# Moving one small product ahead of two others in an attention and expert layer: another PSUM bank, an earlier sum, another order of the top-k rounds and of the first weight loads

## The chip, the cores and the metric

The kernel runs on one core of a Trainium2 chip. The metric is the device time of one execution in microseconds (us). Three executions of the kernel before took 2006.5, 2013.35 and 2014.13 us, median 2013.35 us. One further execution, the profiled one, is where all rows of this document come from.

## What is computed

32 images pass through one layer. In the reference's words, cut to what matters:

```python
h = patches(x) @ W_embed + b_embed + pos_embed      # 196 patch tokens an image
h = concat([h, txt], axis=1)                        # + 128 text tokens: 324 tokens of width 256
xn = layernorm(h)
q, k, v = (einsum('bshd,hde->bshe', heads(xn), W) for W in (Wq, Wk, Wv))   # 8 heads of 32
scores = einsum('bnhd,bmhd->bhnm', q, k) * D        # D: causal decay gamma_h ** (n - m)
ret = groupnorm(einsum('bhnm,bmhd->bnhd', scores, v)) * gn_w + gn_b
gated = xn @ W1
h = h + (gated * sigmoid(gated) + ret) @ W2
xn2 = layernorm(h)
probs = softmax(xn2 @ gate_w.T)                     # 8 experts
g, m = top_k(probs.transpose(0, 2, 1), 81)          # each expert takes 81 tokens an image
out = h + scatter_add(m, g * (gelu(xn2[m] @ w1[e]) @ w2[e]))   # 256 -> 1024 -> 256
```

## The kernel before

**Two streams of work.** The attention part goes image by image. Images are taken in nine groups of 2, 4, 4, 4, 4, 4, 4, 4 and 2 (`SIZES`). Once a group is through attention and its 81 tokens for each expert are chosen, the eight experts run over the chosen tokens of the whole group: 324 columns for four images. Experts of one group run between the attention steps of a later group. Nothing decides at run time: `plan()` writes one list of steps, and each engine (PE for matmuls, DVE, ACT, POOL, and the SP queue for loads and stores) walks through the same list and issues what is its own part of each step, in that order. Engines meet only at semaphores. So a PE matmul whose semaphore is late holds back all matmuls that are written behind it.

**The steps of an image** (`("attn", i, p)`), with their lines in the profile:
- p = 0: patch embedding (PE L610). `norm1`: first norm, on DVE the rows L1020 to L1036 and then L1042, which gives `xh`; on POOL, in the same step, `decay_keys` (L1401), which multiplies `xh` by the decay and gives `kt`.
- p = 1: transposes of `xh` (PE L619) into banks 0 and 1 of the PSUM tensor `pa`; ACT L915 and DVE L1117 split them into two halves `xT` (shown as x2T in the profile, the same memory), DVE L1119 makes `kT`.
- p = 2: the product q (PE L644), banks 0 and 1; DVE L1124 reads it out.
- p = 3: the gate product (PE L653), banks 0 and 1; ACT L925 takes its tanh, DVE L1127 makes `s2`, POOL L1387 scales it.
- p = 4: the state product `kt` times `xh` (PE L663), into bank 0; DVE L1132 and L1137 make `sbd` from it.
- p = 5, 6: scores (PE L673), masked by DVE L1102. p = 7: the retention (PE L683 and L688). p = 8: value projection (L701) and group norm. p = 9: transposes (L619 from `sq`) and DVE L1165, which makes `oT`. p = 10: the product with W2 (PE L711, "mix"), banks 2 and 3.
- `post`: DVE L1182 and L1185 add the mix to `h` (this is the layer's sum), then L1011 and L1015 take its statistics. `norm2`: second norm on DVE, ends with L1042, which gives `xs`.
- p = 11: transposes of `xs` (PE L619 from `xs`), banks 2 and 3. p = 12: the router (L719).

**The overlap of two images.** After the mix of image i come p = 1 to 4 of image i+1, and among them `post`, `norm2`, p = 11 and 12 of image i. I call this stretch, from the mix of image i to its router, front i+1; there are 31 fronts with two images in them. It is the stretch that the change is about. `GAP` gives each attention step a number of gap units ahead of it, and `plan()` deals out the expert steps over these units: `mm1` (PE L811, six matmuls; two of them make a pair that ACT L949, L957 and DVE L1281, L1285 turn into the next operand), `mm2` (L833, twelve matmuls), `gather` (PE L791, DVE L1272) and `back` (PE L844). Images 0 to 2 have no expert work to lie between.

**Top-k.** Eleven rounds (`choose`, DVE L1231 to L1234, three passes over 331 values) find the 81 largest. `QUICK` and `CALM` say at which steps how many rounds stand: `CALM` for groups 2 to 7, spread over the first and the second image of the following group. At the second image of these groups the chosen indices go to POOL, which fetches the tokens of two experts with eight indirect loads (L1417), in the list right ahead of `norm1`.

**Start.** ACT's queue issues the loads of W_embed (six, L881 to L884), then of gate, gn_w, gn_b and Wv, Wq, Wk (15), then W1 and W2. The first matmuls fold Wq and Wk (PE L629). The weights' two half-precision parts are made by ACT L920 and DVE L1093 within p = 1 of image 0.

## Time and profile before

| what | value |
|---|---|
| median of three executions | 2013.35 us (2006.5 to 2014.13) |
| profiled execution: its own time | 2005.79 us |
| its span, first to last instruction | 2004.0 us |
| PE busy | 1703.2 us (85%) |
| DVE busy | 1320.9 us (66%) |
| ACT busy | 811.8 us (41%) |
| POOL busy | 768.8 us (38%) |
| granted TensorE clock, mean over the span | 0.928 of full |

Busy time of an engine is a mean over all stages. A row of the timeline reads: start in us from the span's start, duration of the row, engine, line, operation, output <- inputs, shapes, count of instructions; in brackets the idle time of the engine ahead of it and what ended that. Rows of equal instructions that follow each other are merged. The granted clock has two levels here, 1.00 (2.4 GHz) and 0.50 (1.2 GHz).

### The profile page before, as it was taken

The numbers are of one execution on the slowest core, as the hardware profiler recorded it, in microseconds if no ns is written. First come the engines' busy times: TensorE is split into PE (matmuls) and PEld (weight loads), VectorE is DVE, ScalarE is ACT, GpSimd is POOL, SyncE is SP. The second block draws the span as 40 slices with busy tenths as digits, with TensorE's granted clock in tenths as the row PEclk, the third lists the DMA queues.
The fourth block names the chain that finished last, engine by engine and source line by source line (L and its number), as shares of the span: only waits on it lengthen the run. The fifth ranks groups of instructions, "written<-read, shape, count | busy, mean of one in ns | idle before, by whom it ended". The sixth has DMA issues, their size and how long they took to land. (4 is left out here: it accounts for less than half of the span.)

```text
span 2004.0 us, 37994 instructions
## 1 busy us (share of the span) xinstructions
PE 1703.2 (85%) x15037; PEld 1334.3 (67%) x15037; DVE 1320.9 (66%) x3275; ACT 811.8 (41%) x1502; POOL 768.8 (38%) x598
## 2 busy tenths in 40 slices
PE   3666777677989999899989999999989999789887
PEld 2554666566766777677776777777767777566576
DVE  3667677886667766776678667876687666744432
ACT  0221243343444444344444444444434444345464
POOL 0100232125442354326442554236433643355354
PEclk8666887778999999999999999999999999899999
DMA  9765487558776787668767887788777876355575
GB/s 130 167 140 92 73 171 175 148 111 202 157 160 128 162 173 167 119 125 175 164 149 153 154 174 165 149 161 156 164 141 136 178 165 161 94 155 160 147 223 153
DMA packets 215467, 304.60 MB, mean 152 GB/s; under 512 B 60643, under 2 KB 189883, under 8 KB 196859
## 3 DMA queue, kind: packets, MB, share of 16 engines
q1 hardware_dynamic: 139186, 123.86, 38.1%
q10 hardware_dynamic: 20552, 135.65, 19.7%
q0 software_dynamic: 55552, 42.68, 12.9%
q8 instruction: 119, 1.95, 0.4%
q14 instruction: 58, 0.47, 0.1%
HBM read 242.52 MB, written 59.41 MB: 151 GB/s over the span
## 5 line engine op out<-in xcount | busy, mean ns | idle before, releaser
L811 PE MATMUL pf<-xin,wr 128*128 128x324 f16 (+1 forms) x3456 | 490.4, 289 | 75.9 <-ACT h1f L949 60.1
L1432 POOL DMA_INDIRECT out_dram<-y,slout x200 | 354.7, 1773 | 466.2 <-ACT y L977 365.0
L833 PE MATMUL pf<-h,wr 128*128 128x324 f16 (+1 forms) x3456 | 469.6, 293 | 0.0
L811 PEld LDWEIGHTS pf<-xin,wr 128*128 128x128 f16 x3456 | 316.0, 99 | 202.1 <-ACT h1f L949 68.1
L949 ACT ACTIVATE h1f<-pf,wsc 128x324 f32<-128x324 f32 (+1 forms) x576 | 279.8, 498 | 326.1 <-PE pf L811 308.5
L833 PEld LDWEIGHTS pf<-h,wr 128*128 128x128 f16 x3456 | 320.9, 100 | 115.3 <-issue 3.3
L1285 DVE SCALAR_TENSOR_TENSOR h<-h1f,wsc,h 128x648 f16<-128x648 f32 (+1 forms) x288 | 246.2, 865 | 224.4 <-ACT h L957 220.6
L1417 POOL DMA_INDIRECT xg<-x_split,idx x256 | 279.0, 1090 | 274.9 <-DVE idx L1257 143.3
L610 PE MATMUL pa<-we,xt 128*98 128x256 f32 x768 | 176.7, 387 | 0.3 <-ACT xt L908 0.3
L966 ACT COPY yT<-pf 128x324 f32<-128x324 f32 (+1 forms) x144 | 55.4, 400 | 288.6 <-PE pf L833 288.0
L957 ACT ACTIVATE h<-h1f,wsc 128x648 f16<-128x648 f32 (+1 forms) x216 | 167.5, 775 | 7.0
L610 PEld LDWEIGHTS pa<-we,xt 128*98 128x98 f32 x768 | 166.5, 245 | 3.3 <-issue 0.6
L1387 POOL TENSOR_SCALAR s<-s,undo,gn 128x324 f32<-128x324 f32 x64 | 44.6, 790 | 216.4 <-DVE s L1127 202.6
L1102 DVE TENSOR_TENSOR sc<-pa,cst 98x784 f32<-98x784 f32 (+1 forms) x96 | 98.4, 1053 | 38.7 <-PE pa L673 33.0
L928 ACT COPY rT<-pa 128x648 f32<-128x648 f32 x32 | 22.4, 699 | 232.2 <-PE pa L688 232.2
L711 PE MATMUL pa<-w2g,oT 128*98 128x256 f32 (+1 forms) x384 | 96.6, 405 | 21.4 <-DVE oT L1165 21.4
L711 PEld LDWEIGHTS pa<-w2g,oT 128*98 128x98 f32 (+1 forms) x384 | 70.0, 186 | 41.0 <-DVE oT L1165 23.3
L1401 POOL TENSOR_TENSOR kt<-xh,cst 98x512 f32<-98x512 f32 x32 | 42.2, 1320 | 132.3 <-DVE xh L1042 124.8
L1150 DVE TENSOR_REDUCE ss<-sq 128x16 f32<-128x512 f32 x64 | 32.2, 543 | 89.1 <-ACT sq L933 89.1
L653 PE MATMUL pa<-x2T,aw 128*128 128x324 f16 x384 | 67.5, 332 | 15.1 <-DVE qT L1124 15.1
L1392 POOL TENSOR_TENSOR xhl<-xs,xhl 128x768 f16<-128x768 f32 x32 | 67.1, 2096 | 32.8 <-ACT xhl L940 25.6
L977 ACT ACTIVATE y<-pf,gs 128x256 f32<-128x256 f32 (+1 forms) x200 | 78.8, 460 | 0.7 <-PE pf L844 0.7
(146 smaller groups left out, 2261.9 us busy)
## 6 DMA issues: line engine op xcount, KB each, us to landing
wr<-w_split ACTq DMA_DIRECT2D x128, 1024.0 KB, 8.7
xt<-in_x_dram SPq DMA_DIRECT2D x160, 196.0 KB, 6.6
xt<-in_x_dram SPq DMA_DIRECT2D x96, 189.0 KB, 11.4
w_split<-wr SPq DMA_DIRECT2D x16, 1024.0 KB, 5.1
raw<-in_L_ffn_w_dram SPq DMA_DIRECT2D x22, 512.0 KB, 8.3
xe<-in_x_dram SPq DMA_DIRECT2D x32, 196.0 KB, 9.1
out_dram<-h SPq DMA_DIRECT2D x32, 196.0 KB
x_split<-xhl SPq DMA_DIRECT2D x32, 196.0 KB
```

Of the source, the lines that this page charges most:

```text
L610: last = pe.matmul(pa[0:HP, 0, D * c:D * (c + 1)], patches(xt, j, c), we[:, j, :], start=j == 0, stop=j == ES - 1)
L653: last = pe.matmul(pa[:, m, 0:S], aw[:, wp, AW + m, hf, :], xT[:, xp, hf, :], start=hf == 0 and k == 0, stop=hf == DH - 1 and k == 2)
L711: last = pe.matmul(pa[0:n, bank, o:o + D], oT[:, hf, t0:t0 + n], w2g[:, hf, :], start=hf == 0, stop=hf == DH - 1)
L811: last = pe.matmul(pf[:, m % 2, 0:n], wr[:, e % 2, 0, wp, o:o + P], xin[:, e % 2, hf, xp, 0:n], start=k == 0, stop=k == 5)
L833: last = pe.matmul(pf[:, 2 + dh, 0:n], wr[:, e % 2, 1, wp, o:o + P], hidden(e)[:, hp, f, :], start=k == 0, stop=k == 3 * FO - 1)
L949: act.activation(h1f[:, m // 2 % 2, m % 2, 0:n], pf[:, m % 2, 0:n], ACT.Gelu, scale=wsc[:, e % NE, 0:1])\
L957: act.activation(hidden(e)[:, 0, f - 1:f + 1, :], h1f[:, m // 2 % 2, :, 0:n], ACT.Copy, scale=wsc[:, e % NE, 1:2]).then_inc(c_hh, 1)
L977: act.activation(y[0:n, e % 2, c, :], pf[0:n, bank, o:o + D], ACT.Copy, scale=gs[0:n, group_of(e) % 2, e % NE, c:c + 1]).then_inc(c_y, 1)
L1102: return dve.tensor_tensor(dst, src, m, ALU.mult)
L1285: dve.scalar_tensor_tensor(hidden(e)[:, 1, f - 1:f + 1, :], pair, scale, hi, ALU.mult, ALU.subtract)\
L1417: pool.indirect_dma_start(out=xg[0:CAP, e % 2, s, :], out_offset=None, in_=scr_x[g % 3][0:SIZES[g] * S], in_offset=bass.IndirectOffsetOnAx ...
L1432: pool.indirect_dma_start(out=out_rows, out_offset=bass.IndirectOffsetOnAxis(ap=slout[0:n, g % 2, e % NE, c:c + 1], axis=0), in_=y[0:n, e ...
```

## The change

- The state product goes to bank 3 of `pa` instead of bank 0 and stands right behind p = 1, so the order is 1, 4, 2, 3. It no longer waits for `s2`; it waits for `kt`, as before, and for the sum of the image before (`c_h2`), which reads bank 3. The scores (p = 5) now wait for `s2`, and the transposes of p = 11 for `sbd` (`c_state`).
- `post` stands ahead of p = 1 of the next image (before: behind p = 2). `norm2` still follows p = 3, but p = 4 no longer stands between it and p = 11.
- Gap units: 6, 3, 4 and 1 ahead of p = 2, 3, 4 and 11 become 5, 4, 1 and 4.
- Top-k rounds: those at p = 10, p = 2 and `post` move to p = 2, p = 3 and `norm2`.
- Start: the six loads of W_embed come behind the 15 small ones. ACT's and DVE's splitting of the attention weights moves ahead of the first image's norm.

```diff
-GAP = {1: 1, 2: 6, 3: 3, 4: 4, 5: 3, 6: 5, 7: 4, 8: 3, 9: 6, 10: 3, 11: 1, 12: 3}
+GAP = {1: 1, 4: 1, 2: 5, 3: 4, 5: 3, 6: 5, 7: 4, 8: 3, 9: 6, 10: 3, 11: 4, 12: 3}
-CALM = ({"mask": 3, 8: 1, 10: 2, 2: 1, "post": 1}, {"mask": ROUNDS})
+CALM = ({"mask": 3, 8: 1, 2: 2, 3: 1, "norm2": 1}, {"mask": ROUNDS})
...
-        put(GAP[10], ("attn", i, 10), i, 10)
+        put(GAP[10], ("attn", i, 10))
+        put(0, ("post", i))
         if more:
             put(GAP[1], ("attn", i + 1, 1))
-            put(GAP[2], ("attn", i + 1, 2), i, 2)
-        put(0, ("post", i), i, "post")
-        if more:
-            put(GAP[3], ("attn", i + 1, 3))
+            for p in (4, 2, 3):
+                put(GAP[p], ("attn", i + 1, p), i, p)
         put(0, ("norm2", i), i, "norm2")
-        if more:
-            put(GAP[4], ("attn", i + 1, 4), i, 4)
-        elif g:
-            choose(i, 4)
         put(GAP[11], ("attn", i, 11))
...
                 def state(i):
                     pe.wait_ge(c_kt, i + 1)
-                    pe.wait_ge(c_s2, i + 1)
+                    if i:
+                        pe.wait_ge(c_h2, i)
...
-                            last = pe.matmul(pa[:, 0, o:o + P], kt[0:HP, c, P * hf:P * (hf + 1)],
+                            last = pe.matmul(pa[:, 3, o:o + P], kt[0:HP, c, P * hf:P * (hf + 1)],
...
                     elif p == 5:
                         pe.wait_ge(c_state, 2 * i + 1)
+                        pe.wait_ge(c_s2, i + 1)
...
                     elif p == 11:
                         pe.wait_ge(c_xs, i + 1)
+                        if i + 1 < B:
+                            pe.wait_ge(c_state, 2 * i + 3)
```

On PE, front 17 (the mix of image 16 is L711) reads in the program before, from the transposes of `xh` (`pa<-cst,xh`) on; `pa<-xh,kt` is the state product and `pa<-cst,xs` are the transposes of p = 11:

```order
L619 MATMUL pa<-cst,xh 128x128
L833 MATMUL pf<-h1,wr 128x324 x24
L644 MATMUL pa<-x2T,aw 128x324 x6
L833 MATMUL pf<-h1,wr 128x324 x24
L653 MATMUL pa<-x2T,aw 128x324 x12
L811 MATMUL pf<-xin,wr 128x324 x12
L844 MATMUL pf<-cst,yT 128x128 x4
L844 MATMUL pf<-cst,yT 68x128 x2
L663 MATMUL pa<-xh,kt 128x128 x4
L811 MATMUL pf<-xin,wr 128x324 x6
L619 MATMUL pa<-cst,xs 128x128 x6
```

The same place on PE in the changed program, whose lines are numbered a little lower (L614 for L619, L659 for L663, L639 for L644, L648 for L653):

```order
L614 MATMUL pa<-cst,xh 128x128
L659 MATMUL pa<-xh,kt 128x128 x4
L832 MATMUL pf<-h1,wr 128x324 x24
L639 MATMUL pa<-x2T,aw 128x324 x6
L832 MATMUL pf<-h1,wr 128x324 x24
L648 MATMUL pa<-x2T,aw 128x324 x12
L810 MATMUL pf<-xin,wr 128x324 x12
L843 MATMUL pf<-cst,yT 128x128 x4
L843 MATMUL pf<-cst,yT 68x128 x2
L810 MATMUL pf<-xin,wr 128x324 x6
L614 MATMUL pa<-cst,xs 128x128 x6
```

The state product moved from between the gate product and the transposes of `xs` to right behind the transposes of `xh`; the expert work stayed where it was.

On DVE, the same front before, from `xh` to `xs` (the nine small rows of each norm are left out between):

```order
L1042 TENSOR_SCALAR xh<-h,mv,rs 128x256 x3
L1281 TENSOR_SCALAR h1<-h1f,wsc 128x648
L1285 SCALAR_TENSOR_TENSOR h1<-h1f,wsc,h1 128x648 x2
L1272 COPY xin<-pf 128x648 x2
L1117 SCALAR_TENSOR_TENSOR x2T<-pa,x2T 128x648
L1119 TENSOR_TENSOR kT<-pa,cst 128x648
L1264 TENSOR_SCALAR slout<-slot 128x24
L1267 TENSOR_TENSOR gs<-slot,wsc 128x24
L1124 TENSOR_TENSOR qT<-pa,cst 128x648
L1182 TENSOR_TENSOR h2<-pa,h 98x512
L1185 TENSOR_TENSOR h2<-pa,h 128x256
L1011 BN_STATS st2<-h2 128x6 x3
```

And in the changed program (`h2<-pa,h` is the sum, `sbd` the reading of the state product):

```order
L1039 TENSOR_SCALAR xh<-h,mv,rs 128x256 x3
L1276 TENSOR_SCALAR h1<-h1f,wsc 128x648
L1280 SCALAR_TENSOR_TENSOR h1<-h1f,wsc,h1 128x648 x2
L1177 TENSOR_TENSOR h2<-pa,h 98x512
L1180 TENSOR_TENSOR h2<-pa,h 128x256
L1008 BN_STATS st2<-h2 128x6 x3
L1012 BN_AGGR mv2<-st2 128x2 x3
L1267 COPY xin<-pf 128x648 x2
L1114 SCALAR_TENSOR_TENSOR x2T<-pa,x2T 128x648
L1116 TENSOR_TENSOR kT<-pa,cst 128x648
L1127 TENSOR_TENSOR sbd<-pa,cst 128x512
L1132 TENSOR_TENSOR sbd<-sbd 128x2x128
```

The sum and its statistics now stand behind the expert rows of L1276 and L1280 and ahead of the gathered copies (L1267), `xT` and `kT`; `sbd` stands behind `kT`.

On POOL, the order is the same in both programs. In front 20 it reads, in the changed one (eight loads of the chosen tokens, three stores of an expert's result, then `kt`):

```order
L1413 DMA xg<-x_split1,idx 81x512 x8
L1428 DMA out_dram<-y,slout 10368x256 x3
L1397 TENSOR_TENSOR kt<-xh,cst 98x512
L1383 TENSOR_SCALAR s2<-s2,undo,gn 128x324 x2
```

Nothing moved here. What moved is who waits: in front 20 the changed PE has one step of expert work between the transposes of `xh` and the state product:

```order
L614 MATMUL pa<-cst,xh 128x128
L832 MATMUL pf<-h1,wr 128x324 x12
L659 MATMUL pa<-xh,kt 128x128 x4
L832 MATMUL pf<-h1,wr 128x324 x24
L639 MATMUL pa<-x2T,aw 128x324 x6
L832 MATMUL pf<-h1,wr 128x324 x12
L810 MATMUL pf<-xin,wr 128x324 x6
L648 MATMUL pa<-x2T,aw 128x324 x12
```

Before, six rows stood between the two, from L833 x36 to L811 x6, the q and gate products among them.

## Rows read from the trace of the kernel before

**Rows 1.** Waits of PE, 300 to 1900 us: who waited for whom, us in total, times, longest.

```profile
PE pa L619 <- DVE xs L1042: 33.0, 26, 3.8
PE pa L644 <- DVE kT L1119: 16.9, 7, 3.1
```

**Rows 2.** Timeline of PE, front 17.

```profile
954.10 0.75 PE L619 MATMUL pa<-cst,xh 98*128 98x98 f32 x6
...
958.17 0.98 PE L644 MATMUL pa<-x2T,aw 128*128 128x324 f16 x6
...
962.29 1.81 PE L653 MATMUL pa<-x2T,aw 128*128 128x324 f16 x12
...
966.25 1.06 PE L663 MATMUL pa<-xh,kt 98*128 98x128 f32 x8
967.15 0.99 PE L811 MATMUL pf<-xin,wr 128*128 128x324 f16 x6
969.06 0.87 PE L619 MATMUL pa<-cst,xs 128*128 128x128 f32 x6 [0.92 <-DVE xs L1042]
```

**Rows 3.** Timeline of DVE, front 17.

```profile
953.37 2.36 DVE L1285 SCALAR_TENSOR_TENSOR h<-h1f,wsc,h 128x648 f16<-128x648 f32 x2
...
957.21 0.81 DVE L1119 TENSOR_TENSOR kT<-pa,cst 128x648 f32<-128x648 f32 x1
...
959.94 0.68 DVE L1182 TENSOR_TENSOR h<-pa,h 98x512 f32<-98x512 f32 x1
960.54 0.41 DVE L1185 TENSOR_TENSOR h<-pa,h 128x256 f32<-128x256 f32 x1
...
962.10 0.31 DVE L1015 BATCH_NORM_AGGREGATE mv<-st 128x2 f32<-128x6 f32 x3
```

**Rows 4.** Timeline of POOL, fronts 12 and 20.

```profile
693.75 1.76 POOL L1401 TENSOR_TENSOR kt<-xh,cst 98x512 f32<-98x512 f32 x1
...
1111.92 1.44 POOL L1417 DMA_INDIRECT xg<-x_split,idx  x1 [24.61 <-DVE idx L1257]
...
1128.34 1.75 POOL L1401 TENSOR_TENSOR kt<-xh,cst 98x512 f32<-98x512 f32 x1
```

**Rows 5.** Timeline of PE, fronts 12 and 20.

```profile
683.10 0.73 PE L619 MATMUL pa<-cst,xh 98*128 98x98 f32 x6
...
1117.99 5.11 PE L833 MATMUL pf<-h,wr 128*128 128x324 f16 x36
...
1130.21 1.10 PE L663 MATMUL pa<-xh,kt 98*128 98x128 f32 x8
...
1133.47 0.88 PE L619 MATMUL pa<-cst,xs 128*128 128x128 f32 x6 [1.34 <-DVE xs L1042]
```

**Rows 6.** Timeline of DVE, front 20, the second norm's first row.

```profile
1128.85 1.42 DVE L1020 TENSOR_SCALAR va<-mv 128x3 f32<-128x3 f32 x1
```

**Rows 7.** Timeline of all engines, front 19: two top-k rounds, then q.

```profile
1064.09 0.49 DVE L1231 MAX8 top<-val 32x8 f32<-32x331 f32 x1
...
1065.67 0.49 DVE L1231 MAX8 top<-val 32x8 f32<-32x331 f32 x1
...
1069.66 0.98 PE L644 MATMUL pa<-x2T,aw 128*128 128x324 f16 x6 [3.08 <-DVE kT L1119]
```

**Rows 8.** Timeline of DVE and PE, image 0 and the last image.

```profile
42.90 1.27 DVE L1093 SCALAR_TENSOR_TENSOR aw<-h1f,attn_scale,aw 128x256 f16<-128x256 f32 x3
...
52.28 2.05 PE L663 MATMUL pa<-xh,kt 98*128 98x128 f32 x8 [1.84 <-DVE s L1127]
55.12 1.66 PE L673 MATMUL pa<-qT,kT 32*98 32x98 f32 x32 [0.78 <-DVE sbd L1132]
...
1794.53 0.88 PE L619 MATMUL pa<-cst,xs 128*128 128x128 f32 x6 [3.81 <-DVE xs L1042]
```

**Rows 9.** PE after a long wait in front 31, and the window behind it.

```profile
1743.29 0.34 PE L777 MATMUL pa<-cst,pack 32*81 32x32 f32 x1 [7.38 <-DVE pack L1244]
```

**Rows 10.** Window: us, busy (x) of PE, PEld, DVE, ACT, POOL, PEclk, DMA.

```profile
1743.30:1748.00 4.70, 4.70 (x21) 3.32 (x21) 0.74 (x1) 0.00 (x0) 0.00 (x0) 0.53 0.36 18
```

More of the change, by code:

```diff
@@ L125, in images_before @@
     return (n - half + 1) // 2
[L128 to L129 removed]
+QUICK = {"mask": 3, 8: 1, 4: 1, 2: 2, 3: 1, "norm2": ROUNDS}
+CALM = ({"mask": 3, 8: 1, 2: 2, 3: 1, "norm2": 1}, {"mask": ROUNDS})
 def calm(g):
@@ L171, in attention_steps @@
     put(0, ("norm1", 0))
-    for p in (1, 2, 3, 4):
+    for p in (1, 4, 2, 3):
         put(GAP[p], ("attn", 0, p))
@@ L876, in load_attention_weights @@
                 def load_attention_weights():
-                    rows = We.rearrange("(k j) e -> k j e", j=PATCH)
-                    two = slice(2 * PATCH, 3 * PATCH)
-                    for half in range(2):
-                        j, q = JH * half, EX + PATCH * half
-                        act.dma_start(we[CI * half:CI * (half + 1), :, :], rows[:, j:j + ES, :]).then_inc(d_we, 16)
-                        act.dma_start(we[EX:P, 2 * half:2 * half + 2, :], rows[0:P - EX, j + LEFT:j + JH, :])\
-                            .then_inc(d_we, 16)
-                        act.dma_start(we[q:q + PATCH, 4:6, :], rows[two, j + LEFT:j + JH, :]).then_inc(d_we, 16)
                     act.dma_start(small[0:DH * NE, :], gate.rearrange("e (h p) -> (e h) p", h=DH)).then_inc(d_weights, 16)
@@ L894, in load_attention_weights @@
                             act.dma_start(aw32[a, k, :, a], w.rearrange("(h r) d e -> r d h e", h=DH)[r]).then_inc(d_weights, 16)
+                    rows = We.rearrange("(k j) e -> k j e", j=PATCH)
+                    two = slice(2 * PATCH, 3 * PATCH)
+                    for half in range(2):
+                        j, q = JH * half, EX + PATCH * half
+                        act.dma_start(we[CI * half:CI * (half + 1), :, :], rows[:, j:j + ES, :]).then_inc(d_we, 16)
+                        act.dma_start(we[EX:P, 2 * half:2 * half + 2, :], rows[0:P - EX, j + LEFT:j + JH, :])\
+                            .then_inc(d_we, 16)
+                        act.dma_start(we[q:q + PATCH, 4:6, :], rows[two, j + LEFT:j + JH, :]).then_inc(d_we, 16)
                     for m in range(DH):
@@ L912, in attention @@
                         take_left(0)
+                        act.wait_ge(s_v, 7)
+                        for k, r in enumerate((RQ, RG, RG + 1)):
+                            j = min(k, AW)
+                            last = act.activation(aw[:, 0, k, :, :], aw32[:, r, :, :], ACT.Copy, scale=ascale[:, j:j + 1])
+                        last.then_inc(c_awhi, 1)
                     elif p == 1:
@@ L915, in attention @@
                         act.activation(xT[:, 0, :, :], pa[:, 0:2, 0:S], ACT.Copy, scale=XS).then_inc(c_xThi, 1)
-                        if i == 0:
-                            act.wait_ge(s_v, 7)
-                            for k, r in enumerate((RQ, RG, RG + 1)):
-                                j = min(k, AW)
-                                last = act.activation(aw[:, 0, k, :, :], aw32[:, r, :, :], ACT.Copy,
-                                                      scale=ascale[:, j:j + 1])
-                            last.then_inc(c_awhi, 1)
                     elif p == 3:
```

6 lines of the change are left out of this document (2 added, 4 removed).

## The prediction, made before the changed kernel ran

> **What bounds the kernel now.** I read the busy shares first: PE is busy 85% of the span, no other engine over 66%, so a step that moves costs or gives what it does to PE's idle time. Next the waits of PE alone, between 300 and 1900 us, where expert work lies beside attention. There PE waits 26 times, 33.0 us in all, for `xs` with the transposes of p = 11, and 7 times, 16.9 us in all, for `kT` with q [rows 1]. Third, the timelines of one front on PE, DVE and POOL, to see at what time each operand of the moved product is there. The fronts of the steady part, 9 to 28, follow three patterns: ten like front 17 (no top-k rounds), five like front 19 (11, 15, 19, 23, 27, with rounds) and five like front 20 (12, 16, 20, 24, 28, in which POOL fetches tokens).
>
> **The sum's basis.** I add to the profiled execution's own 2005.79 us and scale at the end by 2013.35/2005.79 to the median of the runs.
>
> **Ten fronts like 17.** The moved state product now needs two things early: `kt` and the sum. On DVE the splits of expert rows end at 953.37 + 2.36 = 955.73 us [rows 3]. They stay ahead of the sum, and the mix is over by then. The two adds take from 959.94 to 960.95, 1.01 us [rows 3], so the sum is there at 956.74. PE has done its transposes at 954.85 [rows 2] and now stands at the state product: a new stop of 1.9 us, for matmuls come one behind the other and all of the front is queued behind it. Then q: the whole `post` (959.94 to 962.41, 2.47 us [rows 3]) is pushed ahead of `kT`, which ended at 958.02; it now ends at about 960.5. PE wants q 0.9 us (state) and 3.4 us (two `mm2`) after 956.74, at 961.1. So q is not late; the cover is thin (0.6 us). Last, the second norm. The path gate product, tanh, `s2`, norm, `xs` takes from 962.29 to 969.06, 6.77 us, and nothing of it changes. PE's own work between is less by the state product, 966.25 to 967.15, 0.90 us [rows 2], so the stop at p = 11 grows from 0.92 to 1.82 us. Nothing is gained for this: the state product's result was not waited for here, nor does its reader `sbd` (1.1 us of DVE) free anything that PE waits for. Together 1.9 + 0.9 = 2.8 us a front, ten times: +28 us.
>
> **Five fronts like 19.** Here two rounds stood ahead of `kT`, each 1.58 us (1064.09 to 1065.67), and q waited 3.08 us [rows 7]. `post` takes their place: the stop at q goes (−3.1), the stop at the state product comes (+1.9). At p = 11 the cover loses 0.9 us, and one round now stands between `s2` and the norm, +1.6 us with nothing over it. Net +1.3 us, five times: +6 us.
>
> **Five fronts like 20.** This is the large term. In these fronts POOL has, ahead of `kt`, eight fetches and three stores, which begin at 1111.92 and last until `kt` starts at 1128.34; it ends at 1130.09 [rows 4]. PE is through the transposes of `xh` and begins the expert work behind them at 1117.99, and has, today, twelve microseconds of other work before the state product, which starts at 1130.21, without idle time but just behind `kt` [rows 5]. Front 12 is the same: `kt` ends at 695.51 [rows 4], the transposes at 683.83 [rows 5], 11.7 us before; in front 20 it is 12.1. POOL's list does not change, and what starts it is the index copy of DVE well ahead of the front. In the changed list only one `mm2` stands between the transposes and the state product, 1.65 us (a third of 5.11 [rows 5]). So PE stops for 11.9 (between the two) − 1.65 = 10.25 us, five times 51 us; all of q, gate and expert matmuls is queued behind. After such a stop the TensorE clock is low: after a wait of 7.38 us [rows 9] the next 4.7 us ran at 0.53 of the clock [rows 10], near the lower level (1.2 of 2.4 GHz), a loss of 2.2 us. I take 2.5 for the longer stop: +12 us. At p = 11 the cover loses 0.9 us (state) and 0.83 us (one `mm1`, half of an `mm2`, which now lies ahead of the gate product), and the stop there was 1.34 [rows 5]. Against that, the norm's first small row, stretched to 1.42 us beside POOL's `kt` [rows 6], is no longer beside it, −1. Net +0.7, +4 us. Together 13.4 a front: +67 us. Bounds of the stop: below 0.4 us, if POOL's spans were wrong and only the sum is waited for (the rival below); above 11.9 us, were the one `mm2` no cover.
>
> On the same row the Trainium skill, "GPSIMD Engine Reference", section "Specifications", says that POOL shares its SBUF interfaces with VectorE and contends with instructions that read two SBUF inputs. Were the stretched row ordinary variation instead, the five fronts would cost 1 us more each, 5 us in all.
>
> **The first nine fronts and image 0.** Image 0 gains: today it has gate, `s2`, state, `sbd` and scores one behind the other, from 52.28 to 55.12 [rows 8], 2.8 us that now go, and DVE's splitting of the attention weights (1.27 us [rows 8]) leaves the path between `kT` and q. −4. The six large loads now come behind 15 small ones in a busy DMA; I take 0 for this, between −1 and +2. In fronts 1 to 8 there is little or no expert work to lie over DVE, and `post` moves into the path mix to `kT`, where at most 2.47 us come in [rows 3], while the cover that it leaves (beside q) is not needed. Bounds 0 and 2.47 each; I take 1.5, between them, as part of `post` falls into time in which DVE waits for ACT anyway: +12. Net +8.
>
> **The last fronts.** Fronts 29 and 30 lose the cover of 0.9 us each; in the last image four `mm2` instead of one stand ahead of p = 11 and hide the 3.81 us stop [rows 8]; front 31 gains some 2 us, with more rounds ahead of the `pack` that PE waits 7.38 us for [rows 9]. −4.
>
> **The sum.** 28 + 6 + 67 + 8 − 4 = +105 us, 2111 us for a profiled execution, times 1.0038: 2118 us, 5% slower.
>
> **Rivals.**
> 1. *Slower, but `kt` is in time.* Spans of POOL are rough, and if `kt` were really written long before its row ends, the stop of 51 us, the clock's 12 us and the 4 us with it go, and the five stops for the sum (0.4 us, 2 us) come: 105 − 64 + 2 = 43, so 2057 us. Against it: today's state product starts 0.12 us behind `kt`'s end, DVE's row of 1.42 us lies just where `kt` is said to run, and the eight fetches are real work. 15%.
> 2. *Each short stop pulls the clock down as well.* The new 1.9 us and 1.8 us stops come twice a front. If each brought a stretch at the lower level and lost some 1.7 us (three quarters of the 2.2 above), the ten fronts would add 34 us: 2152 us. Against it: the 0.92 us stops of today are followed by transposes of 0.87 us, not twice that [rows 2]. For it, the Trainium skill, "TensorE: Matmul & The Clock Gate", section "HAM oscillation — how this bites in real kernels", tells of a kernel in which the wait of every tile brought the low clock back. 12%.
> 3. *Faster.* The state product fills idle time instead of making it. One place decides: whether `kt` and the sum are both there when PE has done the transposes of `xh`. If they are, in all fronts, the stops for q in the five fronts go (15.4 us, and at most 8.5 of clock behind them at 1.7 each, as in rival 2), image 0 and the last fronts give 10, 34 us in all with nothing against them: (2006 − 34) × 1.0038, 1980 us. It pays from the point at which DVE's splits end ahead of the mix; they end 0.9 us behind the transposes [rows 2, 3]. 5%.
> 4. *The change doesn't do what it says*, for PE never meets the state product early because expert steps still lie between. In the order of front 17 it stands right behind the transposes. About 0; with mixed cases (some stops partly hidden, near 2085 us) 5%.
>
> **Chances.** My forecast 63%, with 2090 to 2145 us as its own range (early fronts, clock). Slower by over 0.5%, which is about what a measurement can tell from no change: 63 + 15 + 12 + 5 less a few points for what I overlook, 92%; within 0.5% 3%; faster 5%. The range must reach toward both slower rivals: 2070 to 2152 us.
>
> **What would show it.** In the changed profile: the state product with an idle time of some 10 us ahead of it, released by POOL's `kt`, in five fronts 210 to 230 us apart; in ten others some 1.9 us, released by DVE's sum; stops for `xs` grown to about 1.8 us, over 3 in the fronts with rounds; no stop of 3 us at q; PEclk at 0.5 just behind the five long stops; scores of image 0 about 4 us earlier. I am wrong if the state product starts without idle time in front 20, if `kt` ends much earlier than 12 us behind the transposes, or if the time is below 2060 us.

## The result, and the profile after

The changed kernel takes 2158.62 us (median of four executions, 2157.72 to 2162.79), the kernel before, beside it on the same chip, 2009.92 us (2004.1 to 2014.13). The ratio is 1.0754 with a 95% interval of 1.0728 to 1.0781: 7.5% slower. The prediction had the sign, but its 2118 us were 41 us too few and its upper end of 2152 us lies 7 us below the median.

The page of the changed kernel, the busy times and the granted clock in 40 slices:

```profile
span 2156.2 us, 38025 instructions
PE 1749.9 (81%) x15037; PEld 1368.1 (63%) x15037; DVE 1321.5 (61%) x3275; ACT 811.7 (38%) x1502; POOL 766.3 (36%) x598
PEclk8676878888998999989999899999998999989999
```

The span grows from 2004.0 to 2156.2 us, by 152.2. No other engine has more work: DVE 1321.5 us against 1320.9, ACT 811.7 against 811.8, POOL 766.3 against 768.8. PE runs the same 15,037 matmuls, but is busy 1749.9 us instead of 1703.2. So two things are to be explained, not one: **46.7 us of busy time** (the same matmuls, more slowly) and, as span less busy time went from 300.8 to 406.3 us, **105.5 us of idle time**. This split is the most useful thing on the page, and any reader can make it with two subtractions.

Where the two lie is seen when the span is cut at the first transpose of `xh` of each image, and the pieces are added up by the prediction's three patterns. All in us, after less before:

| fronts | forecast | measured | idle | busy |
|---|---|---|---|---|
| ten like 17 (plain) | +28 | +43.9 | +32.5 | +11.4 |
| five like 19 (with rounds) | +6 | +23.2 | +4.0 | +19.2 |
| five like 20 (with fetches) | +67 | +75.4 | +59.2 | +16.3 |
| all else | +4 | +9.7 | +9.8 | −0.2 |

The idle time first. Waits of PE between 300 and 2050 us (who waited for whom, us in total, times, longest):

```profile
PE pa L614 <- DVE xs L1039: 69.7, 27, 9.1
PE pf L810 <- ACT h1f L946: 54.4, 44, 4.3
PE pa L659 <- POOL kt L1397: 53.3, 6, 10.3
PE pa L659 <- DVE h L1180: 30.4, 16, 2.0
```

L659 is the state product at its new place. In [rows 1] it does not appear; now it stops 53.3 us for POOL's `kt` and 30.4 us for DVE's sum. The wait for `xs` has more than doubled from [rows 1]. The wait of q for `kT` is gone (0.3 us in all).

Front 17 on PE (the same place as [rows 2]), then front 20 (as [rows 5]):

```profile
1020.34 0.75 PE L614 MATMUL pa<-cst,xh 98*128 98x98 f32 x6
1023.05 1.13 PE L659 MATMUL pa<-xh,kt 98*128 98x128 f32 x8 [1.96 <-DVE h L1180]
1024.02 3.46 PE L832 MATMUL pf<-h,wr 128*128 128x324 f16 x24
1027.32 0.99 PE L639 MATMUL pa<-x2T,aw 128*128 128x324 f16 x6
...
1038.21 0.87 PE L614 MATMUL pa<-cst,xs 128*128 128x128 f32 x6 [1.81 <-DVE xs L1039]
...
1193.32 1.81 PE L832 MATMUL pf<-h,wr 128*128 128x324 f16 x12
1205.46 2.08 PE L659 MATMUL pa<-xh,kt 98*128 98x128 f32 x8 [10.33 <-POOL kt L1397]
1207.33 4.50 PE L832 MATMUL pf<-h,wr 128*128 128x324 f16 x24
...
1221.99 0.88 PE L614 MATMUL pa<-cst,xs 128*128 128x128 f32 x6 [2.07 <-DVE xs L1039]
```

The stops have the sizes forecast for them: 1.96 us for the sum, 10.33 us for `kt`, 1.81 and 2.07 us for `xs` (0.92 and 1.34 before), no stop of q. What DVE did ahead of the stop for the sum is as in [rows 3], but for the sum's new place, and POOL's work ahead of `kt` is as in [rows 4]. Here are DVE in front 17 and POOL in front 20:

```profile
1019.61 2.37 DVE L1280 SCALAR_TENSOR_TENSOR h<-h1f,wsc,h 128x648 f16<-128x648 f32 x2
1021.89 0.68 DVE L1177 TENSOR_TENSOR h<-pa,h 98x512 f32<-98x512 f32 x1
1022.49 0.41 DVE L1180 TENSOR_TENSOR h<-pa,h 128x256 f32<-128x256 f32 x1
```

```profile
1187.25 1.43 POOL L1413 DMA_INDIRECT xg<-x_split,idx  x1 [25.86 <-DVE idx L1252]
...
1202.53 1.80 POOL L1428 DMA_INDIRECT out_dram<-y,slout  x1 [0.30 <-issue]
1203.66 1.75 POOL L1397 TENSOR_TENSOR kt<-xh,cst 98x512 f32<-98x512 f32 x1
```

Now the busy time. In front 17 the state product takes 1.13 us behind its stop. In front 19, with the same stop, it takes 2.05 us:

```profile
1137.91 2.05 PE L659 MATMUL pa<-xh,kt 98*128 98x128 f32 x8 [1.96 <-DVE h L1180]
1139.75 4.16 PE L832 MATMUL pf<-h,wr 128*128 128x324 f16 x24
...
1155.72 0.88 PE L614 MATMUL pa<-cst,xs 128*128 128x128 f32 x6 [2.89 <-DVE xs L1039]
1156.43 1.82 PE L810 MATMUL pf<-xin,wr 128*128 128x324 f16 x12
```

And in front 15 the transposes and expert matmuls behind the `xs` stop take almost twice their usual 0.88 and 1.82 us as well:

```profile
909.92 1.54 PE L614 MATMUL pa<-cst,xs 128*128 128x128 f32 x6 [2.89 <-DVE xs L1039]
911.25 3.45 PE L810 MATMUL pf<-xin,wr 128*128 128x324 f16 x12
914.49 2.57 PE L715 MATMUL pa<-gateT,x2T 128*128 128x8 f32 x12
```

Twice the time for the same matmuls is the lower clock level. A state product of this length stands behind the 1.95 us stop in eight of the fifteen fronts that have it (9, 11, 15, 19, 22, 23, 26, 27), slow transposes of `xs` in fronts 11, 15 and 27, slow expert matmuls right behind the state product in 21 and 25. Behind the five stops of 10.1 to 10.3 us it is slow every time (2.07 to 2.08 us). The mean granted clock between 500 and 1750 us says the same, 0.98 before and 0.94 after (the same stretch of time, in which the changed kernel gets less far; columns: window, its us, busy (x) of PE, PEld, DVE, ACT, POOL, PEclk, DMA, GB/s). Before:

```profile
500.00:1750.00 1250.00, 1156.16 (x10191) 894.20 (x10191) 878.53 (x2192) 545.68 (x993) 532.91 (x409) 0.98 0.74 154
```

After:

```profile
500.00:1750.00 1250.00, 1073.04 (x9169) 828.41 (x9162) 784.24 (x1924) 482.25 (x879) 478.02 (x371) 0.94 0.67 137
```

### The profile page after: what moved, and what is told of

Same layout as the page of the kernel before. It is cut to its first block and busy times, and to the rows that moved or that the text cites. A ratio compares the mean times of both kernels' runs of the same rounds, so it can differ in the third digit from the quotient of the medians.

```text
span 2156.2 us, 38025 instructions
## 1 busy us (share of the span) xinstructions
PE 1749.9 (81%) x15037; PEld 1368.1 (63%) x15037; DVE 1321.5 (61%) x3275; ACT 811.7 (38%) x1502; POOL 766.3 (36%) x598
## 3 DMA queue, kind: packets, MB, share of 16 engines
q8 instruction: 119, 1.95, 0.4%
## 5 line engine op out<-in xcount | busy, mean ns | idle before, releaser
L810 PE MATMUL pf<-xin,wr 128*128 128x324 f16 (+1 forms) x3456 | 504.7, 295 | 79.0 <-ACT h1f L946 63.4
L832 PE MATMUL pf<-h,wr 128*128 128x324 f16 (+1 forms) x3456 | 479.8, 296 | 0.0
L810 PEld LDWEIGHTS pf<-xin,wr 128*128 128x128 f16 x3456 | 321.8, 101 | 211.9 <-ACT h1f L946 72.0
L1280 DVE SCALAR_TENSOR_TENSOR h<-h1f,wsc,h 128x648 f16<-128x648 f32 (+1 forms) x288 | 248.9, 874 | 254.7 <-ACT h L954 250.9
L832 PEld LDWEIGHTS pf<-h,wr 128*128 128x128 f16 x3456 | 325.7, 101 | 121.1 <-issue 3.4
L659 PE MATMUL pa<-xh,kt 98*128 98x128 f32 x256 | 49.9, 356 | 88.8 <-POOL kt L1397 57.4
L614 PE MATMUL pa<-cst,xs 128*128 128x128 f32 x192 | 35.3, 333 | 89.3 <-DVE xs L1039 89.3
L659 PEld LDWEIGHTS pa<-xh,kt 98*128 98x128 f32 x256 | 43.2, 255 | 94.9 <-POOL kt L1397 60.6
L1122 DVE SCALAR_TENSOR_TENSOR s<-oT,pa 128x648 f32<-128x648 f32 x32 | 26.5, 829 | 105.4 <-ACT oT L922 105.4
L614 PEld LDWEIGHTS pa<-cst,xs 128*128 128x128 f32 x192 | 26.1, 169 | 99.9 <-DVE xs L1039 99.8
```

The source lines that it names most:

```text
L614: last = pe.transpose(dst[:, bank + hf, t0:t0 + n], src[0:n, c, P * hf:P * (hf + 1)], ident[0:n, 0:n])
L659: last = pe.matmul(pa[:, 3, o:o + P], kt[0:HP, c, P * hf:P * (hf + 1)], xh[0:HP, c, P * hf:P * (hf + 1)], start=True, stop=True)
L810: last = pe.matmul(pf[:, m % 2, 0:n], wr[:, e % 2, 0, wp, o:o + P], xin[:, e % 2, hf, xp, 0:n], start=k == 0, stop=k == 5)
L832: last = pe.matmul(pf[:, 2 + dh, 0:n], wr[:, e % 2, 1, wp, o:o + P], hidden(e)[:, hp, f, :], start=k == 0, stop=k == 3 * FO - 1)
L1280: dve.scalar_tensor_tensor(hidden(e)[:, 1, f - 1:f + 1, :], pair, scale, hi, ALU.mult, ALU.subtract)\
```

## The experiments

In the tables "idle" is the span less PE's busy time, and the busy time is given without the useless matmuls where a kernel has some. Each ratio is against the kernel before on the same chip. Two kernels of the table mostly ran on different chips, on which the median of the kernel before lies between 2004.07 and 2009.92 us, and executions of one kernel spread by up to 18 us (1996.29 to 2014.46 for the kernel before on one chip); span, busy and idle time are those of one execution each. So differences of a few us between two rows say little.

| kernel | median us | ratio, 95% interval | span | PE busy | idle |
|---|---|---|---|---|---|
| before | 2009.92 | 1 | 2004.0 | 1703.2 | 300.8 |
| after | 2158.62 | 1.0754 (1.0728 to 1.0781) | 2156.2 | 1749.9 | 406.3 |
| e1_kt_first | 2110.13 | 1.0516 (1.0476 to 1.0557) | 2104.6 | 1745.0 | 359.6 |
| e2_filled | 2122.88 | 1.0571 (1.0530 to 1.0613) | 2122.5 | 1717.0 | 323.1 |
| e3_post_only | 2060.09 | 1.0281 (1.0237 to 1.0325) | 2055.2 | 1721.5 | 333.7 |
| e4_start_only | 2005.11 | 1.0011 (0.9986 to 1.0036) | 2003.1 | 1707.5 | 295.6 |
| e5_later_state | 2072.73 | 1.0335 (1.0311 to 1.0359) | 2071.3 | 1731.4 | 339.9 |
| e6_before_rounds | 1999.98 | 0.9968 (0.9952 to 0.9985) | 2002.9 | 1702.4 | 300.5 |
| e7_before_kt_first | 2018.40 | 1.0069 (1.0050 to 1.0089) | 2010.0 | 1705.4 | 304.6 |
| e8_later_rounds | 2048.87 | 1.0211 (1.0184 to 1.0238) | 2047.4 | 1704.9 | 342.5 |
| e9_round_only | 2127.83 | 1.0603 (1.0571 to 1.0636) | 2129.1 | 1727.3 | 401.8 |
| e10_fill_short | 2140.18 | 1.0664 (1.0635 to 1.0693) | 2135.5 | 1731.5 | 373.1 |
| e11_rounds_b | 1981.99 | 0.9872 (0.9849 to 0.9896) | 1979.7 | 1692.1 | 287.6 |
| e12_rounds_c | 1993.22 | 0.9927 (0.9904 to 0.9949) | 1991.1 | 1699.0 | 292.1 |
| e13_fill_long | 2152.00 | 1.0733 (1.0689 to 1.0777) | 2148.4 | 1745.1 | 351.6 |
| e14_all | 2065.47 | 1.0296 (1.0254 to 1.0337) | 2062.5 | 1703.5 | 317.8 |

The busy time alone, again without the useless matmuls, by fronts:

| kernel | ten plain | five with rounds | five with fetches | fronts 1 to 8 |
|---|---|---|---|---|
| before | 499.8 | 252.4 | 252.2 | 309.7 |
| after | 511.2 | 271.6 | 268.5 | 306.8 |
| e1_kt_first | 512.6 | 279.2 | 255.3 | 307.3 |
| e2_filled | 502.3 | 255.7 | 255.6 | 314.8 |
| e5_later_state | 506.7 | 270.4 | 261.2 | 305.9 |
| e8_later_rounds | 505.8 | 246.8 | 254.8 | 307.1 |
| e9_round_only | 506.4 | 254.0 | 265.6 | 309.1 |
| e10_fill_short | 500.4 | 252.6 | 274.5 | 312.0 |
| e13_fill_long | 514.9 | 273.1 | 261.7 | 309.0 |
| e14_all | 502.7 | 245.2 | 256.7 | 312.0 |

The last column shows how far such a figure moves by itself: e1, e2, e9, e10, e13 and e14 edit nothing in fronts 1 to 8 of the changed kernel, and PE's busy time there lies between 306.8 and 314.8 us.

### The long stops: POOL's list

e1_kt_first is the changed kernel with the eight fetches of a calm group (one of those whose rounds follow `CALM`) held back until `kt` is written:

```diff
...
+                late = []
                 for step in steps:
...
                         decay_keys(step[1])
+                        for g in late:
+                            fetch(NE * g)
+                            fetch(NE * g + 1)
+                        late = []
+                    elif step[0] == "index" and calm(step[1]):
+                        late.append(step[1])
```

> The changed kernel with one edit on POOL: in the groups whose indices come at their second image, the eight fetches wait until kt of the next image is written. Theory A (the state product's stop for kt is real, 10.3 us in five fronts, with low clock behind it): kt is there about 1 us behind xh, only the stop for the sum stays (about 0.4 us), so 5 x 10 us plus 5 x 2 to 4 us of clock go: 2159 minus 60 to 72, about 2093 us. Rival B (POOL's row for kt ends late but PE waits for something else): no change, 2159 us. Rival C (the late fetches delay the expert work by as much): 2130 to 2160 us, with a new PE wait at the transposes of the fetched tokens.

48.5 us less than the changed kernel, less than the 60 to 72 us of Theory A. Front 20, PE and then POOL:

```profile
1177.96 1.13 PE L659 MATMUL pa<-xh,kt 98*128 98x128 f32 x8 [1.28 <-DVE h L1180]
```

```profile
1174.10 1.29 POOL L1397 TENSOR_TENSOR kt<-xh,cst 98x512 f32<-98x512 f32 x1 [2.13 <-DVE xh L1039]
1175.58 1.45 POOL L1413 DMA_INDIRECT xg<-x_split,idx  x1 [0.20 <-issue]
```

`kt` is ready before the sum, and the long stop is gone. So it was POOL's order that held it back, nothing in `kt` itself. Idle time fell by 46.7 us: the stop for the sum that is left in these fronts is 1.28 us, not 0.4. Busy time fell by 4.9 us only, but by 13.2 in the five fronts whose stop was shortened: there the state product takes 1.13 us behind the short stop, where it took 2.08 behind the long one. In the five fronts with rounds, whose stops are the same as in the changed kernel, it rose by 7.6 us, and there the transposes of `xs` are slow in all five fronts instead of three. Why the clock was lower there, these runs don't show.

e7_before_kt_first makes the same edit in the kernel before:

> The kernel before, with only the eight fetches behind kt on POOL. Theory A (in the fronts like 20 the second norm was stretched because POOL's kt ran beside it): the stop for xs there falls from 1.3 to 0.9 or below, 2 to 5 us in all, 0.998 of before, not to be told from no change or just so. Rival B: POOL's other work comes later and delays the experts' gathers, slower by 0.2 to 0.5%.

It is 0.7% slower, more than Rival B gave. The wait for `xs` fell from 26.3 to 23.7 us between 500 and 1850 us, as the norm no longer runs beside `kt`, but 6.1 us of waits of the scores for the router's reading on DVE came. These waits are too few to explain a median of 12 us more; the rest stays open. With the state product at its late place `kt` was in time anyway.

### Is the busy time the stops' doing? Filling them

e2_filled puts useless matmuls of operands that are on chip anyway ahead of the state product in fronts 9 to 28, 34 in a short stop and 180 in a long one. They write to a bank of `pf` in which nothing stands to be read, and change no data:

```diff
+                def fill(i):
+                    if not 9 <= i <= 28:
+                        return
+                    e = next(s[1] for s in steps[steps.index(("attn", i, 4)):] if s[0] == "mm2")
+                    pe.wait_ge(c_y, pieces(e))
+                    for _ in range(180 if i % 4 == 0 else 34):
+                        pe.matmul(pf[:, 3, 0:P], ident16[:, :], ident16[:, :], start=True, stop=True)
+
                 def state(i):
+                    fill(i)
...
```

> The changed kernel with useless matmuls added on PE right ahead of the state product in fronts 9 to 28: 34 of 128x128 in half precision (about 1.9 us) in fifteen fronts, 180 (about 10 us) in the five fronts with the late kt, into a PSUM bank that nothing uses then. The result's data are unchanged. Theory A (the 35 us by which the prediction fell short are lost clock: after the stops PE runs at the lower level): no idle time is left in the stop, the stop is as long, but matmuls behind it run at the full level; time falls by 25 to 40 us, to about 2125 us, and the other matmuls' busy time falls back to that of the kernel before. Rival B (the missing time is not clock but more idle time elsewhere): the same 2159 us or more.

35.7 us faster than the changed kernel, though it does 82.4 us of extra work:

```profile
L658 PE MATMUL pf<-ident 128*128 128x128 f16 x1410 | 82.4, 219 | 2.5 <-issue 2.5
```

The useless matmuls only fill the idle time of the stops: it fell by 83.2 us, and they take 82.4. The other waits stayed within 1 us: `xs` is still waited for 45.2 us between 500 and 1850 us, exactly as in the changed kernel. What is left is the clock, and the busy time of the real matmuls says so: 1717.0 us against 1749.9, 32.9 less. e10_fill_short fills only the fifteen short stops, e13_fill_long only the five long ones.

> The changed kernel with 34 useless matmuls put ahead of the state product in the fifteen fronts where it stops 1.95 us for the sum, and none in the five fronts behind the fetches. They take the place of the stop and change no data. Theory A (the short stops carry most of the clock loss): low-clock time between 500 and 1750 us falls from 157 us to below 90, 25 to 30 us less than the changed kernel, about 2130 us, most of the 36 us that filling all twenty stops brought. Rival B (the five long stops carry it): only about 5 us less, 2153 us.

> The changed kernel with 180 useless matmuls put ahead of the state product in the five fronts where it stops for kt behind the fetches (fronts 12, 16, 20, 24, 28), and none in the fifteen others. Filling all twenty stops brought 36 us, filling the fifteen short ones 18.5 us. Theory A (the clock losses of the two kinds add up, each low stretch belongs to the stop ahead of it): about 17 us faster than the changed kernel, 2141 us, TensorE's busy time without the filler near 1735 us against 1749.9. Rival B (the five long stops cost their idle time alone, as when an earlier kt gave back only 4.9 us of busy time): about 5 us, 2153 us, busy time without the filler near 1745 us.

| filled | faster than after, us | busy time less, us |
|---|---|---|
| fifteen short stops (e10) | 18.4 | 18.4 |
| five long stops (e13) | 6.6 | 4.8 |
| both (e2) | 35.7 | 32.9 |

Taken whole, the two parts seem not to add up to the 32.9 us. Taken by kinds of fronts they do. In the fifteen fronts that e10 fills, busy time fell by 29.8 us (10.8 plain, 19.0 with rounds), as Theory A expected; 11.2 us of it were lost in places that e10 doesn't touch, 6.0 in the fronts with fetches and 5.2 in fronts 1 to 8. In the five fronts that e13 fills it fell by 6.8 us. Together that is 36.6 us, and e2, which fills all twenty, has 37.7 us less busy time in them. In time, e13 can't be told from the changed kernel, whose ratio of 1.0754 lies in its interval, so by its time Rival B is the nearer.

What five long stops cost in clock lies between 6.8 us (e13) and 18.9 us (e2 against e10, the same twenty fronts with and without the long fill), with 13.2 us in e1: about the 12 us of the prediction. The short stops carry the larger part, which the prediction had not. The fill is not perfect: in e13 the long stop's matmuls themselves stopped 1.17 us for the issue of more, while they ran in front 20:

```profile
1199.93 8.54 PE L658 MATMUL pf<-ident 128*128 128x128 f16 x150
1209.64 1.83 PE L658 MATMUL pf<-ident 128*128 128x128 f16 x30 [1.17 <-issue]
1211.31 1.11 PE L668 MATMUL pa<-xh,kt 98*128 98x128 f32 x8
```

### The round ahead of the second norm

In the fronts with rounds the change put one round between `s2` and the norm. e9_round_only takes it away (the last rounds come at `norm2` instead, the norm's step first):

```diff
-CALM = ({"mask": 3, 8: 1, 2: 2, 3: 1, "norm2": 1}, {"mask": ROUNDS})
+CALM = ({"mask": 3, 8: 1, 2: 2, "norm2": 2}, {"mask": ROUNDS})
```

> The changed kernel with one edit: in the fronts with top-k rounds the last two rounds come one step later and the norm one step earlier, so that xs is no longer behind two rounds on VectorE. Theory A (the short stops carry the clock loss: with the xs stop of 2.89 us gone from five fronts, the transposes and lg products behind it run at full clock too): about 5 us of idle time and some 15 to 20 us of TensorE's busy time less, 2135 us. Rival B (the clock loss hangs on the five long stops behind the fetches): the idle time alone goes, about 5 us, 2153 us, busy time as in the changed kernel (1749.9 us).

30.8 us less, more than Theory A gave. Front 19:

```profile
1141.42 0.88 PE L614 MATMUL pa<-cst,xs 128*128 128x128 f32 x6 [1.81 <-DVE xs L1039]
```

The stop shrank from 2.89 to 1.81 us, 5 × 1.08 = 5.4 us, and the whole kernel's idle time fell by 4.5. The busy time fell by 22.6 us, 17.6 of them in the five fronts themselves. One microsecond of waiting in five places, all behind another stop of 1.95 us, had cost three to four times its length there. The same edit on another basis gives the same answer below (e8).

Set beside e10, this says more. In the fronts with rounds the change had cost 19.2 us of busy time. Filling the first stop (the sum) and leaving the second at 2.89 us gave back 19.0 of it; shortening the second (`xs`) by 1.08 us and leaving the first gave back 17.6. Either is nearly all of it, so this loss belongs to the two stops together and can't be shared out between them.

### Which part of the change costs

e3_post_only is the kernel before with the sum moved ahead of p = 1, and the rounds placed as in the changed one (`CALM` below, and nearly so `QUICK`, which serves the first groups and is left out here). The state product stays at its late place:

```diff
-CALM = ({"mask": 3, 8: 1, 10: 2, 2: 1, "post": 1}, {"mask": ROUNDS})
+CALM = ({"mask": 3, 8: 1, 2: 2, 3: 1, "norm2": 1}, {"mask": ROUNDS})
...
-        put(GAP[10], ("attn", i, 10), i, 10)
+        put(GAP[10], ("attn", i, 10))
+        put(0, ("post", i))
...
-        put(0, ("post", i), i, "post")
-        if more:
-            put(GAP[3], ("attn", i + 1, 3))
+            put(GAP[3], ("attn", i + 1, 3), i, 3)
```

> The kernel before, with only the sum (post) moved ahead of p = 1 and the top-k rounds placed as in the changed kernel; the state product stays in bank 0 behind the gate product, the start is the old one. Theory A (the early sum costs by itself, since it delays kT, and the state product's 0.9 us no longer covers this): q waits some 2.3 us for kT in the ten plain fronts and about 0 to 2 in those with rounds; with clock losses 30 to 60 us over the kernel before: about 2055 us. Rival B (all of the loss is due to the early state product): 2010 us, within 0.5%.

2.8% slower, 56 us, as Theory A had it. The stop of the new kind is one of q for `kT`, which the sum has pushed back (a plain front):

```profile
977.00 0.98 PE L643 MATMUL pa<-x2T,aw 128*128 128x324 f16 x6 [2.39 <-DVE kT L1118]
```

So the earlier sum and the new place of the rounds cost a good third of the loss by themselves. In the ten plain fronts, where no round stands between the mix and the second norm, e3 already has 35.3 us of the 43.9. The earlier sum can't be had for nothing: whoever stands behind it, q or the state product, waits.

e4_start_only takes over the start's edits (the order of the loads and the early splitting of the weights):

> The kernel before, with only the edits at the start: the six loads of W_embed behind the small ones, and the attention weights split ahead of the first image's norm. Theory A: 1.3 us less between kT and q of image 0, nothing lost by the loads: 2008.6 against 2010 us, not to be told from no change. Rival B: the embedding waits for its weights: 1 to 3 us slower.

1.0011, an interval with 1 in it. In the changed kernel the scores of image 0 start at 51.16 us instead of 55.12 [rows 8], but the start's edits have no part in the result that could be measured.

e5_later_state is e1 with `GAP[4]` at 3 and `GAP[2]` at 3, so that the state product stands two gap units later, and e8_later_rounds is e5 with the rounds of e9:

```diff
-GAP = {1: 1, 4: 1, 2: 5, 3: 4, 5: 3, 6: 5, 7: 4, 8: 3, 9: 6, 10: 3, 11: 4, 12: 3}
+GAP = {1: 1, 4: 3, 2: 3, 3: 4, 5: 3, 6: 5, 7: 4, 8: 3, 9: 6, 10: 3, 11: 4, 12: 3}
```

> e1_kt_first with gap units 3 and 3 instead of 1 and 5 ahead of p = 4 and p = 2: one mm2 (1.65 us; two in the fronts like 20) now lies between the transposes of xh and the state product. Theory A (what the early sum costs is DVE time on the path mix to kT, so that a hidden stop comes back at the next step): the stop for the sum falls from 1.95 to 0.3 us, and q waits 1.3 to 1.4 us for kT instead of 0; net 0.3 us less in fifteen fronts, 1.3 us less in five, and part of the clock loss goes as the stops are split: 2110 minus 10 to 30, about 2090 us. Rival B (the state product's place is what costs): the stop goes and nothing takes its place, 15 x 1.9 + 5 x 1.3 = 35 us and the clock with it, about 2060 us.

> e5_later_state with the one round between s2 and the second norm moved behind the norm. Theory A: the stop for xs in the five fronts with rounds falls from 2.9 to 1.8 us (what the state product's 0.9 us covered before), 5 us, and about as much clock: about 2080 us if e5 is 2090. Rival B (the splits behind the norm are then late): no change against e5.

e5 is 37.4 us faster than e1, more than Theory A's 10 to 30 and less than Rival B's 50. It leaves, of the stops for the sum, 4.6 us in 15; in exchange q waits for `kT`:

```profile
PE pa L639 <- DVE kT L1116: 14.2, 15, 1.0
PE pa L659 <- DVE h L1180: 4.6, 15, 0.3
```

So a stop did come back at the next step, as Theory A said, but only 14.2 us for the 31.2 us by which the stops for the sum fell (35.8 in e1). Idle time is 19.7 us less than in e1 and busy time 13.6 less.

e8 brings the busy time from 1731.4 to 1704.9 us, the level of the kernel before, with no other change than the round ahead of the norm, and with no less idle time (342.5 us against 339.9): the `xs` stops shrank by 5.3 us, and the scores wait longer instead. In the five fronts with rounds busy time fell by 23.6 us. That is e9's finding again.

e14_all is the changed kernel with three remedies: the fetches behind `decay_keys` (e1), the rounds of e9, and 34 useless matmuls in each of the twenty stops for the sum.

> The changed kernel with three remedies together: the fetches behind decay_keys, so that kt is in time (alone: 48 us less), the later rounds and earlier norm in the fronts with rounds (alone: 31 us less), and 34 useless matmuls in place of the sum stop of 1.95 us in all twenty fronts (alone, in fifteen: 18.5 us less; in the five others now the same stop stands). Theory A (stops and the low clock behind them are the whole loss, and the remedies add up): 48 + 31 + 25 = 104 us less than 2158.6, about 2055 us, TensorE's busy time without the filler back near the 1703 us of the kernel before; what is left to the kernel before is the filler's own 41 us and some early fronts. Rival B (they overlap, since the xs stops and the sum stops drew the clock down together): some 85 us less, 2073 us. Rival C (part of the loss has nothing to do with the stops): busy time without the filler stays above 1715 us.

93 us faster than the changed kernel, between the 104 of Theory A and the 85 of Rival B. The real matmuls are busy 1703.5 us, those of the kernel before 1703.2. What is left between the spans, 2062.5 − 2004.0 = 58.5 us, is the useless matmuls, 41.2 us, and idle time, 317.8 − 300.8 = 17.0 us:

```profile
L658 PE MATMUL pf<-ident 128*128 128x128 f16 x680 | 41.2, 219 | 0.0
```

So Rival C falls: nearly all of the 46.7 us of busy time hangs on the stops that the change makes. The equality to 0.3 us is partly luck. In the fronts with rounds e14 lies 7.2 us below the kernel before, for it also lacks that kernel's stops of q; in all else together it lies as much above it. Up to some 7 us could thus have another cause, as the other PSUM bank or the other neighbours of the state product, but that is no more than fronts 1 to 8 move by themselves.

### A version that beats both

The one stop that the change removes in the steady part is that of q behind two rounds, 15.4 us between 500 and 1850 us in five fronts [rows 7]. It can be had without the rest of it, by moving the rounds alone in the kernel before:

```diff
-CALM = ({"mask": 3, 8: 1, 10: 2, 2: 1, "post": 1}, {"mask": ROUNDS})
+CALM = ({"mask": 3, 8: 1, 2: 1, "post": 1, "norm2": 2}, {"mask": ROUNDS})   # e6
+CALM = ({"mask": 3, 8: 1, 2: 1, "post": 1, "norm2": 1}, {"mask": ROUNDS})   # e11
+CALM = ({"mask": 4, 8: 1, 2: 1, "post": 1, "norm2": 1}, {"mask": ROUNDS})   # e12
```

> The kernel before, with only the two top-k rounds of p = 10 moved behind the second norm (five groups). Theory A (the 3.1 us stop of q in the fronts like 19 comes from these two rounds ahead of kT, and nothing is late behind the norm): 5 x 3.1 = 15 us and some 5 us of clock go: 2004 minus 15 to 20, about 1986 us, 0.991 of before. Rival B (the two rounds, 3.2 us on DVE behind the norm, delay the splits, and the gelu of the third and fourth mm1 waits for them as much): within 0.5% of before, with the waits of L811 for ACT up by 10 us.

> The kernel before, with the order of VectorE's work in the fronts with rounds changed: two rounds ahead, then the post part, then the norm, and the rest of the rounds in the second image's mask. The earlier form of this (ratio 0.9968) had removed 15.4 us of waits of q for kT and gained 9.7 us of waits of the lg product for VectorE. Theory A (that new wait is the round that stood ahead of the norm): it goes, low clock stays near 41 us between 500 and 1750 us, ratio about 0.992, 1990 to 1995 us. Rival B (the fifth round moved into the next image makes its index late, and the lookup and what follows wait there): 0.997 to 1.002, with a new wait in the fronts behind.

> The kernel before with the same order (two rounds, post, one round, norm) and one round more left to the first image's mask, so the second image's ends at the same place as before. Theory A (the waits of q for kT, 15.4 us, go and nothing comes for them): ratio about 0.993. Rival B (the work moved into the mask steps delays the first image's own products by as much): 0.998 to 1.003.

In e6 (0.9968, Rival B's range of within 0.5%) the q stop goes and another comes for it behind the two rounds at `norm2`, one of the scores for the router's reading:

```profile
1084.35 0.95 PE L673 MATMUL pa<-qT,kT 32*98 32x98 f32 x32 [2.10 <-DVE lg L1170]
```

With one round fewer there (e11) neither is left in front 19, and the ratio is 0.9872, 1.3% faster than before, more than either theory gave (PE, front 19):

```profile
1049.69 0.98 PE L644 MATMUL pa<-x2T,aw 128*128 128x324 f16 x6
...
1060.83 0.87 PE L619 MATMUL pa<-cst,xs 128*128 128x128 f32 x6 [1.15 <-DVE xs L1042]
...
1067.03 0.95 PE L673 MATMUL pa<-qT,kT 32*98 32x98 f32 x32
```

The span fell by 24.3 us, 13.2 of idle time and 11.1 of busy time: again nearly as much from the clock as from the waiting. e12, which leaves the missing round to the first image's mask, is as expected (0.9927). That e11 is 0.55% better than e12 lies mostly in the pieces that begin with fronts 10, 14, 18, 22 and 26, where the first images' masks stand: 270.8 us together against 279.1 in e12. Why one round more costs so much there stays open.

## Why the prediction was wrong, point by point

- **The state product, right behind the transposes, meets its operands late.** Right. Forecast 1.9 us for the sum in fronts like 17, measured 1.96; forecast 10.25 us for `kt` in front 20, measured 10.33. POOL's eight fetches were the cause: with them behind `kt`, the three stores are done before `xh` is there (e1).
- **q is not late.** Right, and as close as said: its wait for `kT` is 0.3 us in all.
- **The `xs` stop.** Right in fronts like 17 (1.82 forecast, 1.81 measured) and like 20 (net +0.7; 1.34 became 2.07). In fronts with rounds the stop was forecast at over 3 us and is 2.89. But there the sum priced a microsecond at a microsecond, and in e9 1.08 us less of stop gave back 3.5 us of busy time a front besides. The norm's first small row in front 20, 1.42 us beside `kt` [rows 6], takes 0.16 us in the changed kernel, as the sum had it.
- **The clock: the step that failed.** The sum took 12 us of clock for the five long stops and put it at nothing for the thirty short ones, of 1.8 to 2.9 us, that the change makes or lengthens in the fifteen other steady fronts. Measured, busy time grew by 46.7 us. The long stops' fronts have 16.3 of it, so that term was about right. The 30.6 us in the fifteen fronts with short stops (11.4 in ten plain, 19.2 in five with rounds) are what was missing, and filling one short stop in each of these fronts gives back 29.8 (e10). The forecast's busy time would have been 1715 us; 34.7 us were missing there, of the 47.2 us by which the span's growth (152.2) passed the forecast 105. The other 12.5 us are idle time: 4.5 in the plain fronts, 4.2 in those with fetches, and the rest, on balance, in the early ones.
- **Rival 2 had the mechanism** (each short stop pulls the clock down, 34 us in the ten plain fronts, 2152 us), at 12%. That its time comes nearest is partly luck: the ten plain fronts lost 11.4 us of busy time where it had 34, and the five with rounds, of which it had not spoken, 19.2. The argument against it was the stretch behind today's 0.92 us stops, where the clock stayed up [rows 2]. That reading was true and its use was not: a 0.92 us stop with nothing near it says little on a 1.95 us one with a second of 1.81 or 2.89 us 15 to 18 us behind. What the prediction named there of the Trainium skill ("TensorE: Matmul & The Clock Gate", section "HAM oscillation — how this bites in real kernels": in a kernel whose loads keep the matmuls waiting some 3 to 5 us a tile, every wait brings the low clock back) spoke for the rival. The trace agrees in part: the state product runs at the low clock behind all five stops of 10.1 to 10.3 us, and behind eight of the fifteen of 1.95 us.
- **Five fronts like 20.** 67 us forecast, 75.4 measured, 59.2 of idle time where the sum had 55 and 16.3 of busy time where it had 12.
- **Early fronts, start and end.** Forecast +8 and −4, measured about +11 and −2. Scores of image 0 came 4.0 us sooner, as said, and e4 shows that the start's edits are worth nothing. In the last image the 3.81 us stop [rows 8] is gone.
- **Rivals 1, 3 and 4.** `kt` was not in time, the place of the state product did not fill idle time, and the change does what it says. Rival 1's time was added up wrongly: its terms of 51, 12 and 4 us make 67, not 64, so it should have read about 2054 us; nothing hangs on it.

What stays open is why, of fronts with the same stops, some run on at the low clock and others don't, and why the busy time of unedited fronts moves by several us from run to run. The total is settled but for some 7 us (e14), and so is its place by kinds of fronts.

## What to carry to other kernels

Split a slowdown first into the bounding engine's idle time and its busy time at an equal count of instructions: the second was the matmul engine's clock here, and 31% of the loss. Then make the same split by kinds of places before comparing experiments: the sums over the whole kernel seemed to say that long stops cost hardly any clock and that filling short and long ones doesn't add up, and by fronts neither holds. When an edit adds stops to a matmul stream, don't put the clock at nothing behind the short ones, nor in proportion to their length. Fronts with stops of 1.96 and 1.81 us lost 1.1 us of busy time each, those with 1.95 and 2.89 us 3.8. A product moved ahead gains nothing if its result was not waited for, and pays for the latest of its operands, which may stand on a queue (here POOL's fetches) that the list of waits of the old profile did not name.

## What was unexpected of the hardware

- Useless work made the kernel faster: 1,410 more matmuls, 82.4 us, and 35.7 us less time (e2).
- The same stop is followed by either clock. Behind 1.95 to 1.96 us of idle time the state product took 1.13 us in front 17 and 2.05 us in front 19, and behind 2.89 us the transposes took 1.54 us in front 15 and 0.88 us in front 19.
- Two stops that follow each other can cost clock only together: in the fronts with rounds, filling the first gave back 19.0 of 19.2 us, and shortening the second by 1.08 us gave back 17.6 (e10, e9).
- Busy time moves where nothing was edited: 306.8 to 314.8 us in fronts 1 to 8, and 7.6 us more in the fronts with rounds when the long stops of others went (e1).
